# One gathered tile in 56 moved from GpSimd to row-by-row DMAs of SyncE in a graph kernel

## What was changed

Of each eight chunks in a relation round, the seventh tile of the last one is no longer gathered by GpSimd. SyncE reads that tile's 128 table positions into registers, four to a load, and issues one DMA of one row for each, 18 or 19 after each of the first seven chunks, into a tile of its own (`kept`). At the eighth chunk it waits for all of them, and for the buffer to be free, and copies `kept` into the buffer with one more DMA. The list of positions (source x 8 + type) is computed once by VectorE and kept in DRAM. The last four chunks of each round are as before.

```diff
+    OCT = 2 * BUFFERS
+    OCTS = (QUADS - 1) // 2
+    HANDED = [P * k // (OCT - 1) for k in range(OCT)]
...
+        hand_dram = nc.dram_tensor("hand_dram", [OCTS + 1, P], I32).ap()
+        hand_idx = sb("hand_idx", [1, P], I32)
+        kept = sb("kept", [P, D], F32)
...
+            def list_hand(o):
+                sp.wait_ge(hand_read, 1)
+                sp.dma_start(hand_idx[:, :], hand_dram[ds(o, 1), :]).then_inc(hand_listed, 16)
+
+            def fetch_hand(r, k):
+                for p in range(HANDED[k], HANDED[k + 1], 4):
+                    some = min(4, HANDED[k + 1] - p)
+                    at = nc.values_load_multi_w_load_instructions(
+                        hand_idx[0:1, p:p + some], engines=(sp.engine,), min_val=0, max_val=NP * NR - 1,
+                        skip_runtime_bounds_check_because="sources are nodes and types are relations")[1]
+                    for x in range(some):
+                        sp.dma_start(kept[p + x:p + x + 1, :], rel_table[r % 2][ds(at[x], 1), :]
+                                     ).then_inc(hand_fetched[k], 16)
+
+            def rel_chunks(r, following):
...
+                sp.wait_ge(rel_stored, 16 * NW * (r + 1))
+                list_hand(0)
+                with sp.Fori(0, OCTS) as i:
+                    sp.wait_ge(hand_listed, 16 * (OCTS * r + r + 1) + 16 * i)
+                    carry_wait(sp)
+                    for k in range(OCT):
+                        c, b = OCT * i + k, k % BUFFERS
+                        of_oct = 2 * FETCHED - (b == BUFFERS - 1)
+                        if k == OCT - 1:
+                            for x in range(OCT - 1):
+                                sp.wait_ge(hand_fetched[x], 16 * (HANDED[x + 1] - HANDED[x]) * (OCTS * r + 1)
+                                           + 16 * (HANDED[x + 1] - HANDED[x]) * i)
+                                carry_wait(sp)
+                            sp.wait_ge(R["rows_taken"], r * NCH + OCT + OCT * i)
+                            carry_wait(sp)
+                            sp.dma_start(gath[:, b * TILES + FETCHED - 1, :], kept[:, :]).then_inc(hand_placed, 16)
+                            sp.sem_inc(hand_read, 1)
+                            list_hand(i + 1)
+                            sp.wait_ge(hand_placed, 16 * (OCTS * r + 1) + 16 * i)
+                            carry_wait(sp)
+                        gathered(b, r * per[b] + (FETCHED if k < BUFFERS else of_oct) + of_oct * i)
+                        ready()
+                        load_indices(R, c + BUFFERS, b, rel_sb)
+                        load_row(c + 3, masked + c + 3, (b + 1) % 2)
+                        if k < OCT - 1:
+                            fetch_hand(r, k)
...
-            with sp.Fori(0, RLAYERS - 1) as r:
-                chunks(R, r, rel_sb, (R, rel_sb))
-            chunks(R, RLAYERS - 1, rel_sb, None)
+            for r in range(RLAYERS):
+                rel_chunks(r, r < RLAYERS - 1)
...
-                with pool.Fori(0, QUADS - 1) as i:
-                    for b in range(BUFFERS):
-                        gather(R, rel_table[r % 2], r, i, b, "rows_taken", FETCHED)
+                with pool.Fori(0, OCTS) as i:
+                    for k in range(OCT):
+                        gather(R, rel_table[r % 2], r, 2 * i + k // BUFFERS, k % BUFFERS, "rows_taken",
+                               FETCHED - (k == OCT - 1))
...
+            dve.wait_ge(hand_loaded, 32)
+            nc.vector.scalar_tensor_tensor(hand_s, hand_s, float(NR), hand_t, ALU.mult, ALU.add).then_inc(hand_made, 1)
```

More of the change, by code:

```diff
@@ L38, with gnn_kernel @@
 EPS = 1e-5
-def gnn_kernel(nc, xT, x_rows, src, dst, etype, dst_rows, src_rows, edge_attr,
+def gnn_kernel(nc, xT, x_rows, src, dst, etype, dst_rows, src_rows, hand_src, hand_type, edge_attr,
                msg_w, msg_b, upd_w, upd_b,
@@ L53, in gnn_kernel @@
     QUADS = NCH // BUFFERS
+    OCT = 2 * BUFFERS
+    OCTS = (QUADS - 1) // 2
+    HANDED = [P * k // (OCT - 1) for k in range(OCT)]
+    assert QUADS == 2 * OCTS + 1
     GN = GROUP * P
@@ L170, in gnn_kernel @@
         candidate = spare[:, 2 * CHUNK + 4 * P:2 * CHUNK + 4 * P + NCH].bitcast(I32)
+        hand_at = 2 * CHUNK + 4 * P + NCH + NR * D
+        hand_s, hand_t = (spare[0:OCTS + 1, hand_at + k * P:hand_at + (k + 1) * P].bitcast(I32) for k in range(2))
         w_tmp = spare[0:D, 2 * CHUNK + 4 * P + NCH:2 * CHUNK + 4 * P + NCH + NR * D] \
@@ L263, in gnn_kernel @@
         chunk_loaded = sem("chunk_loaded")
+        hand_loaded = sem("hand_loaded")
+        hand_made = sem("hand_made")
+        hand_stored = sem("hand_stored")
+        hand_listed = sem("hand_listed")
+        hand_read = sem("hand_read")
+        hand_fetched = [sem(f"hand_fetched{k}") for k in range(OCT - 1)]
+        hand_placed = sem("hand_placed")
         last_loaded = sem("last_loaded")
@@ L465, in _ @@
                          (bias_bc[:, r, :], bi.unsqueeze(0).to_broadcast([P, D]))]
+            sp.dma_start(hand_s, hand_src).then_inc(hand_loaded, 16)
+            sp.dma_start(hand_t, hand_type).then_inc(hand_loaded, 16)
             assert len(late) == LATE
@@ new lines, in rel_chunks, with gathered, ready @@
+            def rel_chunks(r, following):
+                masked = (LAYERS + r) * NCH
+                def gathered(b, tiles):
+                    sp.wait_ge(R["gathered"][b], 16 * tiles)
+                def ready():
+                    sp.sem_inc(R["rows_ready"], 1)
+                per = [2 * (QUADS // 2) * FETCHED + LAST[b] - (OCTS if b == BUFFERS - 1 else 0) for b in range(BUFFERS)]
+                sp.wait_ge(rel_stored, 16 * NW * (r + 1))
[24 more added lines that the diff above has]
+                            fetch_hand(r, k)
+                for b in range(BUFFERS):
+                    c = NCH - BUFFERS + b
+                    gathered(b, (r + 1) * per[b])
+                    ready()
+                    if following:
+                        load_indices(R, b, b, rel_sb)
+                    if following or b < 3:
+                        load_row(c + 3 if c + 3 < NCH else c + 3 - NCH, masked + c + 3, (b + 1) % 2)
@@ L539, in _ @@
                              ).then_inc(M["place_loaded"][q], 16)
+            sp.wait_ge(hand_made, 1)
+            sp.dma_start(hand_dram, hand_s).then_inc(hand_stored, 16)
+            sp.wait_ge(hand_stored, 16)
+            sp.sem_inc(hand_read, 1)
             load_row(2, 2, 0)
@@ L543, in _ @@
             chunks(M, LAYERS - 1, src, (R, rel_sb))
-            with sp.Fori(0, RLAYERS - 1) as r:
-                chunks(R, r, rel_sb, (R, rel_sb))
-            chunks(R, RLAYERS - 1, rel_sb, None)
+            for r in range(RLAYERS):
+                rel_chunks(r, r < RLAYERS - 1)
+            sp.wait_ge(hand_listed, 16 * (OCTS + 1) * RLAYERS)
             sp.wait_ge(out_stored, 16 * NG)
@@ L1491, in layouts, with hand @@
     cols = [np.ascontiguousarray(a.reshape(-1, P).T) for a in (s, d, t)]
+    def hand(a):
+        rows_of = a.reshape(-1, TILES, P)[2 * BUFFERS - 1::2 * BUFFERS, FETCHED - 1]
+        return np.concatenate([rows_of, rows_of[:1]])
     arrays = {"xT": np.ascontiguousarray(xp.T), "x_rows": xp, "src": cols[0], "dst": cols[1], "etype": cols[2],
@@ L1494, in layouts @@
               "src_rows": np.ascontiguousarray(s.reshape(-1, TILES, P)[:, TILES - 1]),
+              "hand_src": hand(s), "hand_type": hand(t),
               "edge_attr": np.ascontiguousarray(attr.reshape(-1, TILES, P, attr.shape[1]).transpose(0, 1, 3, 2)
```

## What the kernel has to compute

```python
def _rgcn_layer(h, src, dst, etype, bases, coef, wself, bias):
    W = jnp.einsum('rb,bio->rio', coef, bases)
    hproj = jnp.einsum('ni,rio->rno', h, W)          # 8 relations x nodes x 64
    msgs = hproj[etype, src]                         # one row of 64 floats per edge
    agg = jax.ops.segment_sum(msgs, dst, num_segments=h.shape[0])
    return agg + h @ wself + bias
```

## Baseline

| what | us |
|---|---|
| median of 3 runs | 8829.16 (8824.3 to 8829.7) |
| profiled execution, its own time | 8822.78 |
| its span | 8820.9 |
| TensorE matmul busy | 7557.4 (86%) |
| VectorE busy | 6520.0 (74%) |
| GpSimd busy | 6484.2 (74%), of it 2589.9 in gathers from rel_table |
| ScalarE busy | 2898.1 (33%) |
| share of GpSimd's gathers (L572) in the chain that ended last | 43% |

### Its profile

How to read it: one execution, slowest core, us unless ns; L and a number is a source line. 1 busy time by engine, 2 the same in 40 slices (tenths; PEclk the granted TensorE clock), 3 DMA queues, 4 the chain that set the end, 5 groups by cost and what they waited for, 6 DMA issues and landing times.

```text
span 8820.9 us, 217270 instructions
## 1 busy us (share of the span) xinstructions
PE 7557.4 (86%) x68964; PEld 6015.7 (68%) x68965; DVE 6520.0 (74%) x9681; ACT 2898.1 (33%) x3746; POOL 6484.2 (74%) x6856
## 2 busy tenths in 40 slices
PE   7888888888888888888888887888888888888887
PEld 6777777767777776766667765666666666666666
DVE  7776777767777767766667767777788778888787
ACT  4443444344444434434444442111111122222222
POOL 6777777777777776777777775777777767777776
PEclk9999999999999999999999998888999888888888
DMA  4333333323333333333333331222212211111111
GB/s 95 74 72 71 73 72 73 71 68 73 72 74 72 73 71 74 73 75 77 76 78 72 78 77 35 43 43 42 43 38 39 43 38 35 35 35 35 35 34 33
DMA packets 716479, 527.48 MB, mean 60 GB/s; under 512 B 315407, under 2 KB 518260, under 8 KB 716246
## 3 DMA queue, kind: packets, MB, share of 16 engines
q0 software_dynamic: 218880, 224.57, 13.9%
q1 hardware_dynamic: 455494, 267.27, 12.1%
q10 hardware_dynamic: 41970, 33.78, 1.2%
HBM read 490.74 MB, written 32.62 MB: 59 GB/s over the span
## 4 chain that ended last, share of the span: by engine, by line
POOL 43%; PE 26%; issue 20%; DVE 4%; DVEq 2%; DMA 2%; ACT 1%; POOLq 0%; ACTq 0%; SPq 0%
POOL gath L572 43%; PE found L849 15%; PE pre L865 3%; PE sums L840 3%; PE pre L832 3%; DVEq L433 1%; PE x_sums L840 1%; PE step_ps L987 1%; DMA gath<-rel_table,idx 1%; DVE picked L1090 1%; PE pre L902 1%; DVE hot L1110 0%; DVE mask L1083 0%; DMA gath<-msg_table,idx 0%; DMA row<-row_dram 0%
## 5 line engine op out<-in xcount | busy, mean ns | idle before, releaser
L572 POOL DMA_INDIRECT gath<-msg_table,idx x4104 | 3888.9, 948 | 1396.1 <-issue 1291.6
L849 PE MATMUL found<-b,mask 128*128 128x256 bf16 x38220 | 4474.1, 279 | 454.9 <-DVE picked L1090 430.7
L849 PEld LDWEIGHTS found<-b,mask 128*128 128x128 bf16 x38220 | 3799.3, 102 | 1459.4 <-issue 615.9
L572 POOL DMA_INDIRECT gath<-rel_table,idx x2736 | 2589.9, 947 | 918.4 <-issue 904.1
L1083 DVE TENSOR_TENSOR mask<-col_ps,row 128x1664 bf16<-128x1664 f32 x982 | 1849.7, 1884 | 222.4 <-DMA row<-row_dram 221.3
L1110 DVE TENSOR_TENSOR hot<-col_ps,dst_rel 128x1024 fp32r<-128x1024 f32 x980 | 1190.9, 1215 | 13.8 <-PE sums L840 13.4
L840 PEld LDWEIGHTS sums<-m,hot 128*128 128x128 f32 x7840 | 994.6, 199 | 302.1 <-issue 195.9
L840 PE MATMUL sums<-m,hot 128*128 128x128 f32 x7840 | 1108.4, 286 | 65.4 <-issue 40.4
L865 PE MATMUL pre<-w_e_diag,attr 128*128 (+1 forms) x1176 | 716.0, 693 | 405.2 <-issue 375.1
L622 ACT ACTIVATE apart<-places,minus_place 128x1024 bf16<-128x1024 int16 x588 | 675.3, 1148 | 1003.9 <-DMA places<-place_dram 844.0
L787 ACT ACTIVATE pre<-gath 128x512 f32 (+1 forms) x392 | 235.8, 601 | 1884.4 <-SPq L494 1095.0
(11 more groups left out here) (156 smaller groups left out, 4593.8 us busy)
## 6 DMA issues: line engine op xcount, KB each, us to landing
places<-place_dram SPq DMA_DIRECT2D x588, 256.0 KB
gath<-msg_table,idx POOLq DMA_INDIRECT x4104
row<-row_dram SPq DMA_DIRECT2D x982, 64.0 KB
gath<-rel_table,idx POOLq DMA_INDIRECT x2736
attr<-in_edge_attr SPq DMA_DIRECT2D x588, 64.0 KB
rel_table<-rel_buffer ACTq DMA_DIRECT2D x98, 256.0 KB
idx<-in_src SPq DMA_DIRECT2D x584, 4.0 KB
idx<-rel_sb SPq DMA_DIRECT2D x392, 4.0 KB
```

The costliest lines, as they stand in the source:

```text
L572: pool.indirect_dma_start(gath[:, b * TILES + u, :], None, table, bass.IndirectOffsetOnAxis(ap=idx[b][:, u:u + 1], axis=0)).then_inc(S["ga ...
L849: last = nc.tensor.matmul(found[:, 0:wins * D], mask[q][:, i, :], b3[:, k, CANDIDATES * i:CANDIDATES * i + wins, :].rearrange("p w d -> p ...
```

## Expected

SyncE was to bound the relation rounds: 12 + 4 + 18 + 42 = 76 us per eight chunks against GpSimd's about 69, 48 x 7 = 330 us more, with 60 us of gathers saved; forecast 9130 us, range 8770 to 9600.

## Timing with the edit

Run time went up by 19.6%.

| kernel | us, median | ratio to before (95% interval) |
|---|---|---|
| before | 8827.49 (8822.76 to 8829.7) | |
| with the change | 10555.1 (10553.53 to 10557.97) | 1.1959 (1.1942 to 1.1975) |

The change made the kernel 1728 us slower, nearly 20%, where about 300 us were forecast. The profiled execution had a span of 10553.3 us. Lines of its page follow: the span, the shares of the chain that ended last, GpSimd's gathers in a relation round, and the row DMAs.

The account below looks back on a forecast made before the run.

Parts of the forecast that it names:

- GpSimd sets the pace before, and 48 gathers fewer are worth 60 us: Relation rounds: chunks come at the pace of GpSimd's gathers, about 8.7 us; 48 x 1.24 = 60 us saved.
- SyncE becomes the limiter: Relation rounds: SyncE, announcing rows in order, sets the pace, about 7 us more per group, 330 us; chance of slower 0.60.
- A register load takes 0.55 us on SyncE, 32 of them 18 us: SyncE's register loads for eight chunks: 0.55 us each, taken from VectorE and TensorE medians; 32 take 18 us.
- A row costs 0.33 us, 42 us for 128: SyncE's one-row DMA issues for eight chunks: estimated 0.33 us each with address work, 42 us for 128.
- The slot of 0.21 + 0.05 us: Part of a row's cost on SyncE: a one-partition transfer holds it 0.21 us, with 0.05 us between slots.
- the address work, put at 0.07 us: Part of a row's cost on SyncE: some 0.07 us of address work added to the DMA slot and gap.
- Old work and placing take 16 us: SyncE per eight chunks: old work 8 x 1.5 = 12 us, placing and its landing some 4 us.
- The sum: 76 us a group: SyncE's time for eight chunks in a relation round: 12 + 4 + 18 + 42 = 76 us.
- 7 us of forecast excess: Per group of eight chunks: SyncE's 76 us against about 69 with one gather fewer; 48 x 7 = 330 us.
- The top of the range, 9600 us: Upper end of the forecast kernel time, whose range was 8770 to 9600 us.
- The other side, a row at 0.26 us or less, 8775 us: Relation rounds: cheaper rows or register loads keep SyncE hidden behind GpSimd, kernel 8775 us; chance of faster 0.34.

## Afterwards

### Why the prediction was wrong, though its direction and mechanism held

The main cause of the 1728 us: SyncE, which announces each chunk's rows and loads its indices in order, was given more work than GpSimd's pace leaves room for. With the change a group of eight chunks takes 106.1 us instead of 70, and SyncE's wait for gathers fell from 2814.5 us to 10.4 us. With the row fetches, their register loads and the waits for the rows taken out, and all else of the change kept, the kernel took 8759.3 us, which is 68.75 us a group; 48 groups x (106.1 - 68.75) = 1793 us on top give 10552 us, and 10555.1 were measured.

- *GpSimd sets the pace before, and 48 gathers fewer are worth 60 us.* Held: with the row fetches taken out the kernel ran 64 us faster than before (ratio 0.9927, 0.991 to 0.9944). The gain is there inside the change, buried under the new limit.
- *SyncE becomes the limiter.* Held, and it is not the traffic: with all 6144 one-row transfers kept, but from fixed positions, so without register loads and address work, the kernel took 8763.7 us.
- *A register load takes 0.55 us on SyncE, 32 of them 18 us.* This is the step that missed most. There are 35 loads a group, since shares of 18 and 19 rows don't divide by four, and they take 32.2 us. The 0.55 came from two medians: TensorE's loads are of two registers each, and VectorE's, of four, have two lengths, so that their median of 0.644 us is the length of hardly any of them. The lengths of VectorE alternate from chunk to chunk, as the kernel reads four values from place 2 x chunk, and every other one of these places is a multiple of four. In the second relation round all 195 loads of four follow this, without exception. Two neighbouring ones of the kernel before, from place 78 and from place 80:

```profile
L433 DVEq TENSOR_LOAD <-range_row x1: 973/973/973, 7444.0 to 7444.0; - x1
L433 DVEq TENSOR_LOAD <-range_row x1: 342/342/342, 7453.2 to 7453.2; - x1
```

  So the trace before the change already held the step that was missed. On SyncE a load of four registers from a position divisible by four took about 0.55 us, nearly any other with four 1.03 to 1.14, with three 0.93, with two 0.72. With the shares moved to multiples of four, which also makes the loads 32 instead of 35, and nothing else changed the kernel took 9841.1 us: this accounts for 714 us of the 1728. (The Trainium skill, DMA: Bandwidth & Descriptors, section Latency and other measured facts, puts the floor of such a load at about 600 ns; on the fours this trace has loads of 0.49 to 0.59 us, below that floor, and the measurement decides.)
- *A row costs 0.33 us, 42 us for 128.* It was 0.42 us, 54 us. The slot of 0.21 + 0.05 us was nearly right (0.29 us a row measured with fixed positions); the address work, put at 0.07 us, is 0.13: with addresses reused it fell to 0.32 us a row. 128 x 0.09 = 12 us of each group.
- *Old work and placing take 16 us.* About 20 us, what is left of 106.1 after loads and rows. The old work of a chunk, 1.4 to 1.5 us from the last row to the next load, was right. The stretch around the placing copy took 9.5 us and holds the old work of two chunks, so the copy and its waits were some 6.5 us and not 4.
- *The sum: 76 us a group.* With the three terms corrected it is 32 + 54 + 20 = 106 us. Each term was off by a quarter to four fifths, all in one direction; but only what lies above GpSimd's 69 us counts, so 7 us of forecast excess became 37: a group 40% longer than forecast made the loss over five times as large. (The time before less the 60 us of gathers is 8769, and 7 us a group give 8769 + 48 x 7 = 9105 us; the 9130 forecast stands 25 us above its own sum, which explains nothing of the miss.) The top of the range, 9600 us, is what a row cost of 0.41 us gives with the loads as cheap as assumed, so the range was much too narrow for a difference of two large numbers.
- *The other side, a row at 0.26 us or less, 8775 us.* That SyncE can stay hidden is so: with rows from fixed positions and no loads the kernel took 8763.7 us, with all 35 loads and one row for each 8768.6, and with one load in five and addresses reused, just past the crossing, 8827.0. But a row cost 0.29 us even without a register address, and 0.42 us with its own.

TensorE's granted clock fell from 0.89 to 0.75 in the relation rounds. It was not the cause: the chain of waits of these rounds is SyncE's, with 36% in row issues and 30% in register loads, and no line of TensorE has more than 0.2% of it. TensorE was busy for 70% of the rounds instead of 86% as ScalarE, which it waits for, itself waited for SyncE, and where SyncE's loads were shorter (shares on multiples of four) the granted clock was 0.79.

### What to carry to other kernels

An idle engine can be the one whose signals all others wait for; its room is what it waits in one chunk (here 7.3 us), and work put there counted nothing up to that room and in full above it. So price such work by start-to-start spacing of the whole pattern (load, address, slot), not by its slots, and widen the range where the result is a small difference of large sums. Read a load's duration by engine, by number of registers and by place, not as a median over all: here a median lay between two lengths that alternated. And see in the trace that what an experiment keeps is really there.

### What the runs showed of the hardware that was not expected

- A register load of SyncE from the on-chip list: four registers from a multiple of four 32-bit values 0.49 to 0.59 us (0.46 to 0.98, median 0.55, with all shares on fours); four from any other place 1.03 to 1.14 us in nine cases of ten, 1.66 us at most; three 0.93; two 0.72, also where they start on a four. Off the short form each register adds 0.20 us. VectorE's loads of four in the kernel before had the same two forms, 0.34 and 0.97 us. Why the place matters no run shows. Two shares of the kernel with the change, one share between them, show both forms (loads with start between 7820 and 7826 us, from positions 40 to 48, and between 7846 and 7858 us, from positions 73 to 89):

```profile
L546 SPq TENSOR_LOAD <-hand_idx x3: 552/552/579, 7820.8 to 7825.3; - x3
```

```profile
L546 SPq TENSOR_LOAD <-hand_idx x5: 725/1122/1139, 7846.0 to 7857.2; - x5
```

- A 256-byte one-row DMA held SyncE's queue for 0.23 us, an index issue of 4 KB for 0.50. The next instruction of SyncE started only after the slot, so small DMAs cost by their number: start to start 0.29 us each from a fixed address, 0.32 us from a register address already worked out, 0.42 us from a newly loaded one. (By the Trainium skill, Perfetto Trace Analysis, section DMA Instruction — HWDGE (DVE, Sync), the profiled slot lasts until the descriptors are made and the sequencer is free again; the trace agrees, as no two slots of SyncE overlap.)
- 6144 extra one-row transfers from fixed positions next to GpSimd's gathers changed the time by 4 us (8763.7 against 8759.3 us; the intervals of the two ratios to the kernel before overlap).
